# Where the rounding of a layer's input is done: VectorE or GpSimd, in the first quantised feed-forward

## What was changed

F0's rounding of the input goes from VectorE to GpSimd, by the function that F1 has used. The norm chain of tiles 24 to 31 for F0, and those of tiles 0 to 7 and 8 to 23 for layer 1's attention, are now written between the roundings, at steps -2, 3 and 11; before, GpSimd had them in a row with nothing between.

```diff
@@ -826,11 +826,12 @@
                     butterfly_steps(3, STAGES)
                 if 0 <= v - QUANTISED_FROM < 15:
                     quantised_weight(*divmod(v - QUANTISED_FROM, 3))
-            for first, last in ((0, 8), (8, 24), (24, NT)):
-                norms(NT, first, last)
-            def rounded_F1(stats_before):
-
-                pairs, steps = bit_pairs("F1"), NP + 2
+            norms(NT, 0, 8)
+            norms(NT, 8, 24)
+            def rounded(layer, stats_before):
+
+                pairs = bit_pairs(layer)
+                steps = 0 if layer == "F0" else NP + 2
                 for j in range(-4, NP):
                     u, v = j + 4, j + 2
                     inv = small[:, j % 2, 8:12]
@@ -843,6 +844,14 @@
                             m = pool.tensor_scalar(xq[:, n, :], xn_quad[:, n, :], inv[:, r:r + 1], TO_HALF, ALU.mult,
                                                    ALU.add)
                         m.then_inc(S("bit_qx"), 1)
+                    if layer == "F0":
+                        if j == -2:
+                            norms(stats_before - NT, 24, NT)
+                        elif j == 3:
+                            norms(stats_before, 0, 8)
+                        elif j == 11:
+                            norms(stats_before, 8, 24)
+                        continue
                     if j == 6:
                         pool.wait_ge(S("keep_in"), 16)
                         wait(pool, "L1_pv", NT)
@@ -853,10 +862,10 @@
                                          .broadcast_to([NT, HG, HG, HR])).then_inc(S("mask_f"), 1)
                     if j >= 3 and j % 4 == 3 and j < NP - 1:
                         norms(stats_before, 2 * j - 6, 2 * j + 2)
-                norms(stats_before, NT - 8, NT)
-
-            norms(2 * NT, 0, 8)
-            norms(2 * NT, 8, 24)
+                if layer == "F1":
+                    norms(stats_before, NT - 8, NT)
+
+            rounded("F0", 2 * NT)
             for u in range(NT):
                 if 3 <= u < 10:
                     if u == 3:
@@ -869,7 +878,7 @@
                                    ALU.mult, ALU.add).then_inc(S("L1_xn"), 1)
             norms(3 * NT, 8, 24)
             norms(3 * NT, 24, NT)
-            rounded_F1(4 * NT)
+            rounded("F1", 4 * NT)
 
             if "F2" in phases:
                 def norm_of_quad(c):
@@ -2089,7 +2098,7 @@
                         tile_stats(2 * j + 1)
                     if a or b:
                         dve.wait_ge(S("bit_step"), s_whole)
-                        if a and gated:
+                        if a:
                             past(dve, "bit_qx", pairs + u - 1)
                         s_inv = step(dve.reciprocal(inv[:, cols], whole[:, cols]))
                         m = dve.tensor_tensor(scale[:, cols], ffn_sw[:, cols], whole[:, cols], ALU.mult)
@@ -2097,13 +2106,6 @@
                             m = dve.tensor_scalar(small[:, j % 2, 16:18], whole[:, 0:2], ffn_sw[:, 4:5], None, ALU.mult)
                         m.then_inc(S("bit_inv"), 1)
                         dve.wait_ge(S("bit_step"), s_inv)
-                    if a and not gated:
-                        past(dve, "bit_xt", pairs + u - 1)
-                        for r in range(2):
-                            n = 2 * (u % 2) + r
-                            m = dve.tensor_scalar(xq[:, n, :], xn_quad[:, n, :], inv[:, r:r + 1], TO_HALF, ALU.mult,
-                                                  ALU.add)
-                        m.then_inc(S("bit_qx"), 1)
                     if b:
                         for r in range(2):
                             n = 2 * (v % 2) + r
```

## What the kernel has to compute

```python
def _quant_act(x):
    scale = 127.0 / jnp.clip(jnp.max(jnp.abs(x), axis=-1, keepdims=True), EPS, None)
    xq = jnp.clip(jnp.round(x * scale), -128.0, 127.0) / scale
    return x + jax.lax.stop_gradient(xq - x)

def _bitlinear(x, w):
    return jnp.einsum('bsi,oi->bso', _quant_act(x), _quant_weight(w))
h = jax.nn.gelu(_bitlinear(x, w1), approximate=False)
return _bitlinear(h, w2)
...
x = x + jnp.tanh(g_ffn[0]) * _L0_ffn_ref(_layernorm(x, axis=-1), L0_ffn_w1, L0_ffn_w2)
```

## Where the time went without the edit

| | |
|---|---|
| median of 3 runs | 1052.41 us (1051.12 to 1055.67) |
| profiled execution | 1056.96 us, span 1055.2 us |
| busy over the whole span | PE 86%, DVE 70%, ACT 65%, POOL 45% |
| F0's input rounding, first to last start | 252.9 to 317.0 us, 32 instructions |
| 275 to 290 us, inside F0 | DVE busy 14.83 of 15.00, ACT 12.61, PE 9.28, POOL 3.60 |
| 303 to 319 us, inside F0 | DVE busy 16.00 of 16.00, ACT 12.31, PE 9.76, POOL 1.84 |
| F1's input rounding on POOL | 32 instructions, 365 / 372 / 846 ns (least, median, most) |

### One profiled run, no edit

One profiled execution on the slowest core, in us unless ns is written; L12 is line 12 of the kernel. 1 busy time (PEld: TensorE's weight loads), 2 busy tenths in 40 slices (PEclk: granted clock), 3 DMA queues, 4 the chain that ended last, 5 costly groups with the idle time before them and its releaser, 6 DMA issues.

```text
span 1055.2 us, 29185 instructions
## 1 busy us (share of the span) xinstructions
PE 904.0 (86%) x9556; PEld 561.1 (53%) x9556; DVE 736.6 (70%) x2016; ACT 684.2 (65%) x1499; POOL 470.3 (45%) x1015
## 2 busy tenths in 40 slices
PE   4889988995668856589999998989999899999998
PEld 3744444442336624344455454689854445554798
DVE  4567777774898879977888887454537766667444
ACT  3556556654876657676777764556767677775565
POOL 6422257663205533430123447566641259888300
PEclk9999889997666956889999999999999999999999
DMA  6977568645779997000000000578820001110011
GB/s 189 161 90 100 42 80 90 97 56 127 200 90 178 176 179 117 1 1 2 2 2 13 11 15 23 161 192 254 250 63 22 2 3 42 42 43 22 12 35 35
DMA packets 300443, 84.95 MB, mean 81 GB/s; under 512 B 211929, under 2 KB 287097, under 8 KB 300314
## 3 DMA queue, kind: packets, MB, share of 16 engines
q1 hardware_dynamic: 293962, 67.11, 38.3%
q0 software_dynamic: 5488, 15.88, 4.6%
q10 hardware_dynamic: 864, 0.27, 0.1%
HBM read 50.70 MB, written 35.51 MB: 82 GB/s over the span
## 4 chain that ended last, share of the span: by engine, by line
PE 63%; DVE 21%; issue 8%; POOL 4%; ACT 3%; DMA 1%; SPq 0%; DVEq 0%; ACTq 0%; POOLq 0%
PE bank L1361 16%; DVE nmax L1865 8%; PE bank L1393 7%; PE bank L1706 4%; PE bank L1692 4%; PE bank L1491 3%; PE bank L1375 3%; PE bank L1739 3%; PE bank L1747 3%; PE bank L1364 2%; DVE small L2078 2%; PE bank L1500 2%; PE bank L1351 2%; DVE stats L1786 1%; PE bank L1518 1%
## 5 line engine op out<-in xcount | busy, mean ns | idle before, releaser
L1865 DVE TENSOR_REDUCE nmax<-bank 128x8 f32<-128x1024 f32 x192 | 234.7, 1222 | 126.3 <-PE bank L1364 125.2
L1023 ACT ACTIVATE probs_space<-bank 128x1024 f32<-128x1024 f32 x192 | 196.5, 1023 | 155.5 <-PE bank L1375 154.5
L1361 PE MATMUL bank<-q_one,k_all 32*128 32x512 f32 x768 | 218.8, 638 | 32.6 <-DVE nmax L1865 27.4
L1364 PE MATMUL bank<-k_one,q_all 32*128 32x512 f32 x768 | 218.0, 642 | 1.8 <-DVE nmax L1865 0.9
L1393 PEld LDWEIGHTS bank<-probs_space,vals 128*32 128x32 f32 x3072 | 73.5, 110 | 124.4 <-issue 123.8
L1393 PE MATMUL bank<-probs_space,vals 128*32 128x128 f32 x3072 | 126.3, 283 | 0.0
L1361 PEld LDWEIGHTS bank<-q_one,k_all 32*128 32x128 f32 x768 | 62.2, 185 | 62.1 <-issue 58.2
L653 POOL TENSOR_TENSOR var_b<-stats 128x8 f32<-128x8 f32 (+3 forms) x32 | 6.8, 213 | 172.5 <-DVE stats L1786 171.2
L1033 ACT ACTIVATE k_one<-k_all,one_head 128x512 f32<-128x512 f32 x96 | 68.9, 722 | 20.8 <-DVE k_all L1889 19.3
L752 POOL CAST nmax_parts<-nmax 128x16 bf16<-128x16 f32 x64 | 12.6, 196 | 152.5 <-DVE nmax L1865 138.1
L1375 PE MATMUL bank<-nmax_one,ones_bf 12*128 12x512 bf16 x384 | 79.1, 384 | 0.0
(11 more groups left out here) (340 smaller groups left out, 2240.3 us busy)
## 6 DMA issues: line engine op xcount, KB each, us to landing
expert_rows<-zeros SPq DMA_DIRECT2D x8, 2322.0 KB, 35.3
context<-expert_w SPq DMA_DIRECT2D x31, 322.0 KB
k_one<-expert_w SPq DMA_DIRECT2D x15, 322.0 KB
late<-_L_ffn_down_weights_dram POOLq DMA_DIRECT2D x9, 512.0 KB, 5.0
late<-in_L_ffn_up_weights_dram POOLq DMA_DIRECT2D x9, 512.0 KB, 4.0
q_one<-expert_rows SPq DMA_DIRECT2D x46, 64.5 KB
q_scratch<-late SPq DMA_DIRECT2D x8, 256.0 KB
v_scratch<-moe_w SPq DMA_DIRECT2D x8, 256.0 KB
```

The costliest lines, as they stand in the source:

```text
L1023: act.activation(probs[:, 2 * g:2 * g + 2, :, :].rearrange("k g i q -> k (g i q)"), bank_pair[1][:, :, :].rearrange("k g f -> k (g f)"), A ...
L1361: pe.matmul(bank[2 + s], group(k_all, u, 2 * g + s), group(q_one, u, 2 * g + s), start=not masked, stop=False)
L1364: m = pe.matmul(bank[s], group(q_all, v, 2 * f + s), group(k_one, v, 2 * f + s), start=not masked, stop=True)
L1865: dve.tensor_reduce(nmax[:, u % 2, 0, :].rearrange("q (g i) -> q g i", i=HG)[:, 2 * g:2 * g + 2, :], bank_pair[0][:, :, :].rearrange("q g ...
```

## Timing with the edit

New time over old: 1.0107, so slower.

The changed kernel took 1066.09 us (median of 4 runs, 1059.77 to 1072.62), the kernel before 1054.04 us; the ratio is 1.0107, 95% interval 1.0058 to 1.0156. The profiled execution took 1059.77 us, span 1058.0 us. Ratios leave out executions in a slower state of the chip, which the medians further down include.

A forecast was written before the change was run, and what follows sets the result against it. VectorE was taken to set the pace, within a loop through other engines with hardly any slack. Steady steps +1.5 us, opening steps +0.8 us and norm chains +2 us made +4 us: 1056.3 us, range 1050.5 to 1061.

The forecast's parts named there:

- VectorE sets the pace, and the 0.48 us taken from it turns into idle time: First quantised feed-forward: VectorE has no idle time in a 3.82 us step; removing two roundings, 0.48 us, only leaves it idle.
- the prediction's way to a faster kernel: GpSimd rounds unhindered and the loop has hidden slack: 12 times 0.48 us off, 1046.7 us; faster by over 0.5% given 0.09.
- the loop through TensorE, ScalarE and back: Hidden tile's transposes, ScalarE's copies, Gelu and normalising, then VectorE two steps later: a loop with hardly any slack.
- An ordinary step gets about 0.1 us longer, some 1.5 us in all: Twelve steady steps: hidden transposes start 0.22 us later, over a two-step loop about +0.1 us a step, some +1.5 us.
- The opening steps cost 0.8 us: Two opening steps, where nothing else covers the rounding: about +0.4 us each, +0.8 us.
- The two norm chains cost about 1 us each: Two eight-tile chains, 4.09 us each on GpSimd, delay the next rounding over 1 us: about +1 us each, +2 us.
- The sum is +4 us, all on the path: Steady steps, opening steps and norm chains together lengthen the kernel's time by +4 us, all on the path.

The follow-up runs named there:

- the second comparison: The changed kernel run again with nothing edited, against the kernel before: median 1063.26 us beside 1054.21 us, ratio 1.0091 (1.0060 to 1.0123).

## Review

### Why the prediction was right in the stage and wrong at the end

**The main cause.** The kernel became 1.07% slower (0.58 to 1.56%) because GpSimd finishes the rounding of the input later than VectorE did, and TensorE, which works in order, holds the hidden pair's transposes back behind it. The first quantised feed-forward took 79.8 to 80.1 us in five traces with the change and 76.1 and 76.2 us in two without, 3.7 us more. With the rounding still on GpSimd, but its scale worked out earlier and GpSimd's norm chains (some 4 us each) cut into short pieces between the roundings, the stage took 76.8 us and the time was that of the kernel before: ratio 0.9991 (0.9958 to 1.0024). The rest of the loss lies behind this stage, and the traces place only a part of it.

**VectorE sets the pace, and the 0.48 us taken from it turns into idle time.** Right in kind, too large in size. In this stage VectorE's busy time fell by 4.17 us (64.51 to 60.34 us), where 0.48 us in each of 16 steps would be 7.7 us, and its idle time rose from 11.58 to 19.56 us. A step (one pair of tiles) in which VectorE waits for nothing went from 3.82 to 3.56 us. Two roundings are worth 0.39 us in such a step, as the kernel that did them twice on VectorE shows (4.21 us), and VectorE's rounding of the hidden pair grew from 0.88 to 1.00 us beside GpSimd's. So the prediction's way to a faster kernel, twelve steps at 0.48 us, was too large as well. VectorE was not the only limit, as predicted: in the two traces of the kernel before, two and three of ten steps already took 4.18 or 4.19 us with 0.28 us of idle time on it, so the loop through TensorE, ScalarE and back had hardly any slack.

**An ordinary step gets about 0.1 us longer, some 1.5 us in all.** Right, somewhat too large: its twelve steps at 0.11 us are 1.3 us. The hidden pair's transposes started 1.40 to 1.47 us after the input's scale was ready instead of 1.32 us, where 1.55 us had been forecast. With the chains out of the way (cut into pieces) ten ordinary steps took 40.0 us, in the two traces of the kernel before 39.0 and 39.4 us: 0.06 to 0.10 us a step. When the scale was released earlier instead, steps of 3.62 to 3.78 us appeared where the kernel before had 3.82 us. That the rounding ended late had eaten the gain, and not that GpSimd did it; part of the lateness was the slowing of the two engines by each other, 1.13 us for GpSimd's pair instead of 0.72 us.

**The opening steps cost 0.8 us.** Right: the first two steps took 5.07 and 4.62 us instead of 4.70 and 4.26 us, 0.73 us more.

**The two norm chains cost about 1 us each.** Right in the sum, which was 1.9 us: so much shorter was the stage with the chains in pieces. The chain written at step -2 made the next rounding start 1.96 us after its scale was ready, that written at step 3 1.36 us.

**"The sum is +4 us, all on the path".** This is the step that failed. As the sum of the stage it was right (3.7 us in the mean of the traces), and not by luck, as its three terms came out near their sizes. As the change of the time it was too small: the medians differ by 12 us, with the interval from 6 to 16 us, and the second comparison gives 6 to 13 us (ratio 1.0091, 1.0060 to 1.0123). The sum put what happens behind the stage at nothing and gave no reason for it. From the stage's start to the end, the five traces with the change took 809.5 us on average and the two without 803.6 us, 5.9 us more: 3.7 us in the stage and 2.2 us behind it. In three of the five the last feed-forward took 84.1 to 85.2 us instead of 81.8 us, because TensorE was granted its lower clock for 6.8 to 10.2 us where the last attention ends. Two of the mended kernels show the same with larger numbers: with the chains in pieces the last feed-forward took 86.4 us, and with the scale early, in another feed-forward, 23.9 us at the lower clock went with 10 us more. Added up like that (the extra time from the stage's start to the end, divided by 1054 us), the traces come near to the measured ratios: 1.0066 for 1.0061, 1.0109 for 1.0100, 1.0003 for 0.9991 with both mended, and 1.0070 for 1.0064 when the unchanged kernel rounded twice on VectorE; for the change itself they give 1.0056, just under its interval. This agreement rests on leaving out the attention ahead of the stage. It took 251.1 and 252.0 us in the two traces of the kernel before and 244.3 to 249.9 us in the changed kernel's, so the whole traced executions differ by only 1.6 us on average (1058.4 and 1056.8 us).

**What stays open.** The traced executions of the changed kernel took 1057.4 to 1059.8 us, the others that the comparisons count 1060.2 to 1072.6 us, and none of those left a trace; up to half of the loss is therefore not placed. The granted clock over the whole execution was 0.924 to 0.931 in those others and 0.929 to 0.934 in the traced ones, but the kernel with both remedies had 0.919 to 0.938 and lost nothing, so this mean alone does not place it. Why the lower clock falls on these joints of an attention and the next feed-forward in some executions is not settled either, nor is it shown that the late rounding brings it there. When the unchanged kernel was lengthened in the same stage by 5.0 us, the time rose by 6.8 us (3.0 to 10.5 us), and its trace, too, was 2.4 us longer behind the stage; with the scale early alone the stage was only 2.0 us longer and the time still 1.00% up. So what is paid at the end does not follow from the length of this stage. That the whole loss goes when the rounding no longer ends late is shown by the kernel with both remedies, timed beside the kernel before and not beside the changed kernel, on another chip than the second comparison of the changed kernel; how the loss grows from 3.7 us to 10 us is only partly shown.

### What to carry to other kernels

Before work is taken from the busiest engine, follow the loop that this work stands in: who waits for its result in order, and when does the slower engine deliver it? Here the same rounding on GpSimd, slower at it (0.72 us for a pair instead of 0.48 us), left the time unchanged once it was released 0.6 us earlier and no whole norm chain of some 4 us stood in its queue. Ask, too, what the busiest engine is really rid of: 0.48 us of records were worth 0.26 us a step here, as the records overlap and the engine's next work ran slower beside GpSimd's. In a kernel of about 1050 us, whose executions spread over 10 us and more, a right sum for one stage needs a wider range at the end than the stage itself suggests.

### What the runs showed of the hardware

Two roundings on GpSimd took 0.72 to 0.74 us without VectorE's rounding of the hidden pair beside them and 1.13 us beside it. Then the four instructions ended in turn, 0.23 to 0.28 us apart (in one step VectorE at 299.50, GpSimd 299.74, VectorE 300.02, GpSimd 300.25): single ones grew from 0.37 to 0.62 and 0.53 us on GpSimd, and the second one on VectorE from 0.48 to 0.60 us. With the input's scale early, GpSimd's pair ran mostly beside VectorE's statistics and took 0.72 us; in the feed-forward of layer 1, single roundings wholly beside a row maximum on VectorE kept 0.37 us. The Trainium skill, page "SBUF — State Buffer", section "Who interferes with whom", says that the two engines share a pair of ports under an exclusive lock, that VectorE's `tensor_scalar`, the instruction of these roundings, can take it in a two-port mode, and that its `tensor_reduce`, the row maximum, never does on trn2. The trace agrees with that.

TensorE's granted clock is no fixed property of a place in the program. The joint at 980 us ran at full clock in both traces of the kernel before and in two of five with the change, and had 6.8 to 10.2 us at 1.2 GHz in the other three. In the ten microseconds ahead of it TensorE had been busy for 9.3 to 9.6 us there; in the same ten of the traces without the dip it had been busy for 9.4 to 9.5 us, so the busy share ahead of it does not tell the two apart.
